# A convolution network's front on Trainium2: the shifted image's mean known early, shift and convolution tile by tile

## The chip, the cores and the metric

The kernel runs on the 8 cores of one Trainium2 chip, each with two of the 16 images. The metric is the time of one execution in microseconds on the device, that of the slowest core.

## The reference

The input is x of shape (16, 224, 224, 32). Four layers follow one another, each x = x + layer(gn(x)), where gn is a group norm over 16 groups of two channels and all pixels of an image. Layers 2 and 3 are spectral: a DCT over columns, a DFT over rows, 32 x 32 modes, a channel mix with given complex matrices R, the way back, and a 1 x 1 convolution beside it. Layers 0 and 1 are what is changed here:

```python
def _L0_conv_ref(x, W, b, y):          # x is gn(x)
    mean_feat = jnp.mean(x, axis=(1, 2))
    offsets = jnp.clip(mean_feat @ W + b, 0, 28).astype(jnp.int32)
    dy, dx = (offsets[:, 0], offsets[:, 1])
    ...
    return jnp.where(mask, gathered, 0)    # the image moved down by dy, right by dx

def _L1_conv_ref(x, W, b):             # x is gn(x + moved image)
    xq, wq = ste_sign(x), ste_sign(W)      # +1 or -1
    y = lax.conv_general_dilated(xq, wq.sum(axis=0), (1, 1), 'SAME', ...)   # 3 x 3
    return y + b.sum(axis=0)
```

## The kernel before

**Layout.** A core holds both images in SBUF (`image[0]`, `image[1]`). The 128 partitions are 4 row lanes times 32 channels, and each has 56 lines of 224 pixels. A tile, or unit, is 4 lines, 896 elements of a partition; an image has 14 (`UNITS`).

**Front.** SyncE loads image 0, then image 1 (the last four tiles of it after gathers). VectorE takes image 0's statistics as it lands (`means_0`), ScalarE those of image 1 (two passes per tile into `xsum` and `xsq`). A chain of small steps follows (`take_mean`, `take_var`, `scales`, `wish`, `offsets`), with tiny matmuls of TensorE between them (`shift_average` 0 to 2) that sum over partitions. It ends in `start[b]`, the address from which the moved image is read. GpSimd then issues 14 indirect DMAs (`gather`) that bring the moved image tile by tile from HBM into nine slots. For each tile VectorE masks the strip of the first 28 columns (`mask_shifted`, L910; five of image 1's on GpSimd, `mask_strip`, L365 and L367) and adds the tile, scaled, to the image (`add_shifted`, L934; the first two tiles line by line, L929). ScalarE lowers the part of the image that the moved one does not reach (`lower_strip`, `lower_rows`).

**Mean, signs, convolution.** Each of these adds also gives its sum. When all 14 are in, `center` sums them (L941), a matmul sums over partitions (`shift_average(b, 3)`, L429), and `centered` has the mean `m1`. `signs(c)` (L975) compares 8 lines and their neighbours with m1 and writes bf16 values for the convolution, three slots of chunks in turn; SyncE copies edges between partitions (`load_edges`). TensorE convolves unit by unit in phases 0 and 1, for images 0 and 1 (`conv_line`, L449, and `conv_edges`, L464 and L470) into two PSUM buffers. VectorE adds each unit to the image (`add`, L991).

**Spectra.** Behind each finished unit TensorE turns it (`turn`, L515), ScalarE copies it from PSUM (L703) and squares it for the next mean (`square`, L663), and TensorE takes the columns' DCT (`columns`, L527). `spectrum` and `mix` (L584) are the steps of the spectral layers, put between units by tables (`UNIT_SLOTS`, `pair_slots`). Phases 2 to 5 are the two spectral layers for the two images, in pairs of units. R's 16 sets per pass come by GpSimd's DMA (`load_r`) into slots that share memory with the gathers' slots.

**Order.** Each engine's program is one list, in the order of the loops; engines wait for one another by semaphores with counts. In phase 0 (u = 0 to 13) VectorE's list holds `take_var`, `scales`, `wish` and `offsets` of image 1 around units 0 and 1, and image 1's shift tiles two per unit from unit 4 (`SHIFT_TILES`), `center(1)` after unit 11.

## Time and profile before

| | us |
|---|---|
| median of 3 runs | 436.99 (434.92 to 442.62) |
| the profiled execution | 438.4 |
| its span on the slowest core (core 1) | 436.9 |
| spans of the 8 cores | 422.4 to 436.9 |
| TensorE busy on core 1 | 346.1 (79%) |
| VectorE, ScalarE, GpSimd busy | 263.2, 183.8, 84.2 |

The span runs from the first to the last instruction of a core. A kernel's time is that of its slowest core. Busy time of TensorE is that of its matmuls, whose ends are modelled.

### The profile page before, as it was taken

To read this page: it belongs to the slowest core of one execution; us is meant where nothing else is said; L and a number is where in the kernel's file an instruction comes from. 1 tells how busy PE (TensorE), PEld (TensorE's weight loads), DVE (VectorE), ACT (ScalarE), POOL (GpSimd) and SP (SyncE) were. 2 spreads that over 40 slices of the span, in tenths; PEclk is the share of its full clock that TensorE was granted. 3 is DMA by queue.
4 is the path that set the end of the run, shared out by engine and by line. 5 is a ranking of instruction groups with operands and counts; after the bars stand their busy time and mean duration, and the time that the engine had idled before them with its cause. 6 is when DMAs were issued, how large, how long until landed. Compare 5 with 4: busy or idle time off the path is not lost.

```text
span 436.9 us, 10119 instructions; the slowest of 8 cores (422.4 to 436.9 us)
## 1 busy us (share of the span) xinstructions
PE 346.1 (79%) x3688; PEld 205.7 (47%) x3688; DVE 263.2 (60%) x529; ACT 183.8 (42%) x368; POOL 84.2 (19%) x110
## 2 busy tenths in 40 slices
PE   0011006979889799999899999999999999979995
PEld 0011003425445455655555666655666564645552
DVE  2865796628996856645645534586334478464553
ACT  1019856348456437445256534456555433000000
POOL 9105800264610101321001103000203100200000
PEclk9999999979999899999889999999999999998998
DMA  7999996186602632986502726500726822892445
GB/s 198 326 325 327 313 290 187 24 282 184 191 2 67 215 104 81 295 262 203 188 1 56 231 77 211 203 2 1 210 83 186 298 86 85 255 373 85 159 198 234
DMA packets 21344, 77.50 MB, mean 177 GB/s; under 512 B 2864, under 2 KB 2992, under 8 KB 21296
## 3 DMA queue, kind: packets, MB, share of 16 engines
q0 software_dynamic: 11456, 46.41, 33.2%
q1 hardware_dynamic: 9840, 30.45, 20.9%
q8 instruction: 31, 0.51, 0.5%
q14 instruction: 17, 0.14, 0.1%
HBM read 60.73 MB, written 12.85 MB: 168 GB/s over the span
## 4 chain that ended last, share of the span: by engine, by line
PE 65%; DMA 10%; issue 8%; DVE 7%; ACT 4%; POOL 2%; SPq 2%; DVEq 1%; ACTq 0%; POOLq 0%
PE main L483 16%; PE turned L515 11%; PE main L449 6%; PE vps L527 6%; PE side L584 6%; DMA image<-in_x 5%; PE main L498 4%; PE main L464 3%; PE turned L483 3%; PE side L561 3%; PE side L568 3%; DMA ring<-in_R 3%; DMA ring<-in_x,start 2%; SPq L314 2%; POOL ring L353 2%
## 5 line engine op out<-in xcount | busy, mean ns | idle before, releaser
L703 ACT ACTIVATE tout<-turned 112x512 f32<-112x512 f32 x112 | 61.3, 594 | 99.1 <-PE turned L515 92.7
L483 PE MATMUL main<-image,wnorm 128*128 128x448 f32 x188 | 82.1, 576 | 0.1
L384 POOL DMA_DIRECT2D ring<-in_R x52 | 28.0, 540 | 215.8 <-PE side L584 174.8
L515 PE MATMUL turned<-slate,image 128*112 128x128 f32 x448 | 61.6, 280 | 5.7 <-DVE image L991 3.8
L515 PEld LDWEIGHTS turned<-slate,image 128*112 128x112 f32 x448 | 48.2, 135 | 21.5 <-issue 20.9
L663 ACT ACTIVATE junk<-image,nk 128x896 bf16<-128x896 f32 x56 | 58.0, 1038 | 0.1
L483 PEld LDWEIGHTS main<-image,wnorm 128*128 128x128 f32 x188 | 35.7, 199 | 35.5 <-issue 35.4
L991 DVE SCALAR_TENSOR_TENSOR image<-main,cbias,image 128x896 f32<-128x896 f32 x28 | 32.1, 1148 | 22.6 <-PE main L470 13.6
L527 PE MATMUL vps<-tout,slate 112*32 112x128 f32 x896 | 39.4, 282 | 4.1 <-issue 3.6
L994 DVE SCALAR_TENSOR_TENSOR image<-main,image 128x896 f32<-128x896 f32 x28 | 29.7, 1089 | 21.2 <-PE main L498 19.4
L353 POOL DMA_INDIRECT ring<-in_x,start x19 | 21.9, 1155 | 59.5 <-DVE start L899 53.4
L449 PE MATMUL main<-conv_in,cfull 128*128 128x448 bf16 x120 | 29.4, 388 | 2.1 <-DVE conv_in L975 2.1
L1000 DVE SCALAR_TENSOR_TENSOR image<-main,image 128x896 f32<-128x896 f32 x19 | 20.3, 1086 | 17.2 <-PE main L498 11.0
L527 PEld LDWEIGHTS vps<-tout,slate 112*32 112x32 f32 x896 | 23.1, 110 | 15.9 <-issue 15.8
L584 PE MATMUL side<-ring,stat 128*32 128x128 f32 x736 | 28.1, 276 | 1.8 <-ACT stat L729 1.5
L1068 DVE TENSOR_TENSOR wide<-side,slate 128x512 f32<-128x512 f32 x14 | 9.7, 689 | 31.1 <-PE side L584 31.1
L663 ACT ACTIVATE junk<-image 128x896 bf16<-128x896 f32 x14 | 13.1, 938 | 27.0 <-DMA image<-in_x 27.0
L422 PE MATMUL side<-mv,searly 128*128 128x1 f32 x4 | 1.1, 348 | 28.8 <-DVEq L833 28.6
L584 PEld LDWEIGHTS side<-ring,stat 128*32 128x32 f32 x736 | 18.8, 109 | 8.9 <-issue 8.9
L429 PE MATMUL side<-sm,searly 128*128 128x1 f32 x4 | 0.9, 297 | 27.2 <-DVE sm L941 27.2
L830 DVE BATCH_NORM_STATS2 mixed<-image 128x6 f32<-128x448 f32 x28 | 16.0, 618 | 10.0 <-DMA image<-in_x 9.8
L729 ACT ACTIVATE stat<-wide,gscale 32x256 f32<-32x256 f32 x32 | 14.4, 497 | 13.2 <-DVEq L1044 13.0
(174 smaller groups left out, 520.7 us busy)
## 6 DMA issues: line engine op xcount, KB each, us to landing
ring<-in_R POOLq DMA_DIRECT2D x52, 512.0 KB, 5.9
image<-in_x SPq DMA_DIRECT2D x28, 448.0 KB, 12.8
out<-image SPq DMA_DIRECT2D x28, 448.0 KB, 2.9
conv_in<-in_R POOLq DMA_DIRECT2D x12, 512.0 KB, 7.5
conv_in<-conv_in SPq DMA_DIRECT2D x20, 114.0 KB
shared<-shared SPq DMA_DIRECT2D x8, 114.0 KB
slate<-in_late SPq DMA_DIRECT2D x1, 660.0 KB, 7.3
shared<-in_L_conv_W SPq DMA_DIRECT2D x1, 576.0 KB, 17.4
```

Source lines behind the costliest of these rows:

```text
L353: pool.indirect_dma_start(out=moved[at % SHIFT_RING], out_offset=None, in_=x_gather, in_offset=bass.IndirectOffsetOnAxis(ap=start[b][:, 0: ...
L384: nc.gpsimd.dma_start(rbuf[slot], ins["R"][k // 2, :, s]).then_inc(r_in[slot], 16)
L449: nc.tensor.matmul(banks[:, h, 0:PAIR], cfull[:, tap, :], sign_line(c, UL * n + 2 * h, tap), start=(tap == 0), stop=False, skip_group_chec ...
L483: nc.tensor.matmul(banks[:, h, 0:PAIR], wnorm[b][:], image[b][:, first:first + PAIR], start=True, stop=False, skip_group_check=True)
L515: last = nc.tensor.transpose(turned[0:HALF, h, P * l:P * (l + 1)], image[b][:, first:first + HALF], con["k_ident"])
L527: last = nc.tensor.matmul(vps[32 * l:32 * l + 32, P * g:P * (g + 1)], con["k_dctj"][:, h, :], tout[u % TOUT][:, h, P * l:P * (l + 1)], sta ...
L584: last = nc.tensor.matmul(to[32 * g:32 * g + 32, P * (s % 4):P * (s % 4 + 1)], stat[:, part, s, g, :], rset[r_slot(at)][:, g, part, :], st ...
L663: nc.scalar.activation(junk[taken[0] % 2][:], view, func, accum_out=total, **scale_bias).then_inc(junk_done, 1)
L703: nc.scalar.activation(tout[u % TOUT][:, h, :], turned[0:HALF, h, :], ACT.Copy).then_inc(a_copied, 1)
L991: nc.vector.scalar_tensor_tensor(out=here, in0=banks, scalar=cbias[b][:], in1=here, op0=ALU.add, op1=ALU.add, accum_out=csum[ph][:, n:n + ...
L994: nc.vector.scalar_tensor_tensor(out=here, in0=banks, scalar=0.0, in1=here, op0=ALU.max, op1=ALU.add, accum_out=csum[ph][:, n:n + 1]).then ...
L1000: nc.vector.scalar_tensor_tensor(out=here, in0=banks, scalar=0.0, in1=here, op0=ALU.max, op1=ALU.add).then_inc(main_added, 1)
```

## The change

The mean of the shifted sum is computed before any gather lands. The moved image is the image without its last dy rows and dx columns, so the sum of what it brings is the image's sum less sums over a region. GpSimd folds the last 7 lines (28 rows) and the last 28 columns (`sum_last_rows`, `sum_last_cols`); `outside` on VectorE selects by the offsets and combines. `center` and the adds' own sums go. Tiles 12 and 13 are loaded first (`X_ORDER`).

Shift, signs and convolution then run tile by tile: three shift tiles before `signs(0)`, two more before `signs(1)`, then tile u + 5 in unit u, over both images. Gathers run in the order of tiles into 11 slots (3 from tile 22 on). GpSimd masks every tile but the first two of each image, two gathers behind the issue, and adds the biases of the lowered strip, for image 1 also those of the first two tiles; ScalarE keeps image 0's first two tiles. Image 1's chain moves from units 0 and 1 to units 6 to 10 (`CHAIN_AT`). Six tiles of image 1 are loaded after edges of the first chunks, and half of its sums are taken by ScalarE in units 0 to 6, with the squares of units 0 to 12 after them, two per unit. The first five sets of R are loaded at gather 21, the sixth and later ones behind all gathers.

In the later phases `columns(u - 3)` goes between the two turns, two of ScalarE's eight scalings go to VectorE, rows are turned earlier, and R's sets are spread otherwise in phase 4. The program's SBUF for DMA descriptors is 8192 bytes.

```diff
-SHIFT_UNITS = tuple(range(2, 8)) + (0, 1) + tuple(range(8, UNITS))
-ROW_TILES = (6, 7)
-POOL_MASKS = (3, 5, 9, 11, 13)
-MASK_LAG = 3
+SHIFT_TILES = NB * UNITS
+ROW_UNITS = 2
+MASK_LAG = 2
 R_ALIAS = 4
-SHIFT_RING = RING + 3
-MATRICES_AFTER = 8
-X1_AHEAD = 10
-LOWER_AT = 2
+MOVED = 11
+LAST_MOVED = 3
+X_ORDER = (12, 13) + tuple(range(12))
+X1_AHEAD = 8
+X1_SUMS_AHEAD = 7
+LOWER_AFTER = 4
+CHAIN_AT = 7
+TILES_AHEAD = 5
+LAST_ROWS = MAXOFF // QG
+TAIL = LINES - LAST_ROWS
...
+        def moved_slot(at):
+            return at % MOVED if at < 2 * MOVED else MOVED - LAST_MOVED + (at - 2 * MOVED) % LAST_MOVED
+        def moved_before(at):
+            return max((a for a in range(at) if moved_slot(a) == moved_slot(at)), default=None)
+        def moved_gathers(at):
+            return sum(moved_slot(a) == moved_slot(at) for a in range(at + 1))
+        def masks_done(at):
+            return sum(a % UNITS >= ROW_UNITS for a in range(at + 1))
...
-            for n in range(UNITS):
+            for n in X_ORDER:
                 load_x(0, n)
-            for n in range(UNITS):
-                if n == 3:
-                    sp.dma_start(wraw, ins["L1_conv_W"].rearrange("p (m t c) -> p m t c", m=4, c=C)).then_inc(w_in, 16)
-                if n >= X1_AHEAD:
-                    sp.wait_ge(gathered[n % SHIFT_RING], 16 * (n // SHIFT_RING + 1))
+            sp.dma_start(wraw, ins["L1_conv_W"].rearrange("p (m t c) -> p m t c", m=4, c=C)).then_inc(w_in, 16)
+            for n in X_ORDER[0:X1_AHEAD]:
                 load_x(1, n)
             sp.dma_start(packed["late"][:], ins["late"]).then_inc(late_in, 16)
             for c in range(NB * CHUNKS):
                 load_edges(c)
+                for n in X_ORDER[X1_AHEAD + 2 * c:X1_AHEAD + 2 * c + 2]:
+                    load_x(1, n)
...
-            def gather(b, j):
-                at = UNITS * b + j
-                if at >= SHIFT_RING:
-                    pool.wait_ge(shift_added, at - SHIFT_RING + 1)
+            def gather(at):
+                before = moved_before(at)
+                if before is not None:
+                    pool.wait_ge(shift_added, before + 1)
                 pool.indirect_dma_start(
-                    out=moved[at % SHIFT_RING], out_offset=None, in_=x_gather,
-                    in_offset=bass.IndirectOffsetOnAxis(ap=start[b][:, 0:1], axis=0),
-                    element_offset=UN * SHIFT_UNITS[j]).then_inc(gathered[at % SHIFT_RING], 16)
-            def mask_strip(j):
-                at = UNITS + j
-                pool.wait_ge(gathered[at % SHIFT_RING], 16 * (at // SHIFT_RING + 1))
-                if j == POOL_MASKS[0]:
-                    pool.wait_ge(masks_ready, NB)
-                strip = moved[at % SHIFT_RING].rearrange("p (l q) -> p l q", q=SIZE)[:, :, 0:MAXOFF]
-                nc.gpsimd.tensor_scalar(strip, strip, nmean[1][:], None, ALU.add).then_inc(mean_taken, 1)
-                pool.wait_ge(mean_taken, POOL_MASKS.index(j) + 1)
-                nc.gpsimd.tensor_tensor(strip, strip, cm[:].unsqueeze(1).to_broadcast([P, UL, MAXOFF]),
+                    out=moved[moved_slot(at)], out_offset=None, in_=x_gather,
+                    in_offset=bass.IndirectOffsetOnAxis(ap=start[at // UNITS][:, 0:1], axis=0),
+                    element_offset=UN * (at % UNITS)).then_inc(gathered[moved_slot(at)], 16)
+            def mask_strip(at):
+                pool.wait_ge(gathered[moved_slot(at)], 16 * moved_gathers(at))
+                strip = moved[moved_slot(at)].rearrange("p (l q) -> p l q", q=SIZE)[:, :, 0:MAXOFF]
...
+            def bias_strip(b):
+                first = UL * ROW_UNITS
+                strip = image[b][:, SIZE * first:].rearrange("p (l q) -> p l q", q=SIZE)[:, :, 0:MAXOFF]
+                nc.gpsimd.tensor_tensor(strip, strip, colbias[b][:].unsqueeze(1).to_broadcast([P, LINES - first, MAXOFF]),
+                                        ALU.add).then_inc(strip_biased, 1)
+            def bias_rows():
+                lines = UL * ROW_UNITS
+                rows = image[1][:, 0:SIZE * lines].rearrange("p (l q) -> p l q", q=SIZE)
+                nc.gpsimd.tensor_scalar(rows[:, :, 0:MAXOFF], rows[:, :, 0:MAXOFF], nbias[1][:], None, ALU.add)
+                nc.gpsimd.tensor_tensor(rows[:, :, MAXOFF:], rows[:, :, MAXOFF:],
+                                        rowbias[:].unsqueeze(2).to_broadcast([P, lines, SIZE - MAXOFF]),
+                                        ALU.add).then_inc(rows_biased, 1)
...
+            def sum_last_cols(b):
+                for n in range(UNITS):
+                    pool.wait_ge(x_in[b][n], 16)
+                cols = image[b][:, :].rearrange("p (a l q) -> p a l q", a=2, q=SIZE)[:, :, :, SIZE - MAXOFF:]
+                half = moved[MOVED - 2][:, 0:LINES // 2 * MAXOFF].rearrange("p (a l s) -> p a l s", a=2, s=MAXOFF)
+                quarter = moved[MOVED - 1][:, 0:LINES // 4 * MAXOFF].rearrange("p (a l s) -> p a l s", a=2, s=MAXOFF)
+                fold(half.rearrange("p a l s -> p (a l) s"), cols[:, 0], cols[:, 1])
+                fold(quarter.rearrange("p a l s -> p (a l) s"), half[:, 0], half[:, 1])
+                fold(lastcol[b], quarter[:, 0], quarter[:, 1])
+                pool.sem_inc(regions_ready, 1)
...
-                elif at < SETS:
-                    pool.wait_ge(main_full, UNITS + max(1, s))
+                elif at < RING:
+                    pool.wait_ge(shift_added, 1 + max(a for a in range(SHIFT_TILES) if moved_slot(a) == (s if s < 5 else 8)))
                 else:
                     pool.wait_ge(main_full, 2 * UNITS)
...
+            sum_last_rows(0)
+            sum_last_cols(0)
+            sum_last_rows(1)
             pool.wait_ge(start_ready, 1)
-            for j in range(UNITS):
-                gather(0, j)
+            for at in range(UNITS):
+                gather(at)
+                if at == 3:
+                    pool.wait_ge(masks_ready, 1)
+                    bias_strip(0)
+                if at - MASK_LAG >= ROW_UNITS:
+                    mask_strip(at - MASK_LAG)
+            for at in range(UNITS - MASK_LAG, UNITS):
+                mask_strip(at)
+            pool.wait_ge(shift_added, MOVED)
+            sum_last_cols(1)
             pool.wait_ge(start_ready, 2)
-            for j in range(UNITS + MASK_LAG):
-                if j < UNITS:
-                    gather(1, j)
-                if j - MASK_LAG in POOL_MASKS:
-                    mask_strip(j - MASK_LAG)
+            for at in range(UNITS, SHIFT_TILES):
+                gather(at)
+                if at == UNITS:
+                    pool.wait_ge(masks_ready, 2)
+                    bias_rows()
+                if at == UNITS + 2:
+                    bias_strip(1)
+                if at - MASK_LAG >= UNITS + ROW_UNITS:
+                    mask_strip(at - MASK_LAG)
+                if at == 2 * MOVED - 1:
+                    for s in range(RING - 1):
+                        load_r(0, s)
+            for at in range(SHIFT_TILES - MASK_LAG, SHIFT_TILES):
+                mask_strip(at)
             for k in range(4):
-                for s in range(SETS):
+                for s in range(RING - 1 if k == 0 else 0, SETS):
                     load_r(k, s)
...
-                    if u == 0:
+                    if u == CHAIN_AT:
                         shift_average(1, 0)
                     conv_edges(ph, s)
-                    if u == 0:
+                    if u == CHAIN_AT:
                         shift_average(1, 1)
-                    if u == CENTER_AT:
-                        shift_average(1, 3)
                     first, second, third = UNIT_SLOTS.get(u, ((), (), ()))
                     for i in first:
                         spectrum(0, i)
                     if u >= 1 and u != UNITS:
                         turn(u - 1)
-                    if u == 1:
+                    if u == CHAIN_AT + 1:
                         shift_average(1, 2)
+                    if u == CHAIN_AT + 2:
+                        shift_average(1, 3)
...
-                    if u == 2 * UNITS:
-                        columns(u - 2)
-                    elif turns and pair != 1:
-                        columns(u - 3)
                     for k, i in after_inverse:
                         spectrum(k, i)
                     if turns and u != 2 * UNITS:
                         turn(u - 2)
                     for k, i in between_turns:
                         spectrum(k, i)
+                    if turns and u != 2 * UNITS and pair != 1:
+                        columns(u - 3)
                     if turns:
                         turn(u - 1)
+                    if u == 2 * UNITS:
+                        columns(u - 2)
...
+            def sum_x1(i):
+                n = X_ORDER[i]
+                cols = image[1][:, UN * n:UN * (n + 1)]
+                act.wait_ge(x_in[1][n], 16)
+                take(cols, ACT.Copy, {}, xsum[:, n:n + 1])
+                if i == 0:
+                    act.wait_ge(junk_done, 1)
+                    nc.scalar.activation(nx[:], xsum[:, n:n + 1], ACT.Copy, scale=-1.0 / UN).then_inc(nx_ready, 1)
+                    act.wait_ge(nx_ready, 1)
+                take(cols, ACT.Square, {"bias": nx[:]}, xsq[:, n:n + 1])
...
-                for quad in range(4):
+                for quad in range(1, 4):
...
+            def outside(b):
+                wish_y, wish_x = sm[:, 12:13], sm[:, 13:14]
+                dve.wait_ge(regions_ready, b + 1)
+                last = con["k_lastc"].unsqueeze(1).to_broadcast([P, LAST_ROWS, MAXOFF])
+                tail = image[b][:, SIZE * TAIL:].rearrange("p (l q) -> p l q", q=SIZE)[:, :, SIZE - MAXOFF:]
+                nc.vector.tensor_scalar(sm[:, 34:35], sm[:, 20:21], float(LINES - 8), sm[:, 0:1], ALU.add, ALU.mult)
+                nc.vector.scalar_tensor_tensor(out=sm[:, 38:39], in0=nbias[b][:], scalar=2.0, in1=sm[:, 0:1],
+                                               op0=ALU.mult, op1=ALU.add)
+                nc.vector.tensor_scalar(sm[:, 39:40], lin[b][:, 0:1], -1.0 / NPIX, None, ALU.mult)
+                link(nc.vector.scalar_tensor_tensor(out=corner, in0=last, scalar=wish_x, in1=tail, op0=ALU.is_le, op1=ALU.mult))
+                link(nc.vector.scalar_tensor_tensor(out=lastcol[b], in0=last, scalar=wish_x, in1=lastcol[b],
+                                                    op0=ALU.is_le, op1=ALU.mult, accum_out=sm[:, 32:33]))
+                link(nc.vector.tensor_tensor(corner, lastrow[b], corner, ALU.subtract))
+                link(nc.vector.tensor_reduce(sm[:, 40:40 + LAST_ROWS], corner, AX.X, ALU.add))
+                link(nc.vector.scalar_tensor_tensor(out=lastrow[b][:, 0, 0:LAST_ROWS], in0=con["k_lastr"], scalar=wish_y,
+                                                    in1=sm[:, 40:40 + LAST_ROWS], op0=ALU.is_le, op1=ALU.mult,
+                                                    accum_out=sm[:, 33:34]))
+                link(nc.vector.tensor_scalar(sm[:, 35:36], sm[:, 15:16], float(SIZE - MAXOFF), sm[:, 34:35], ALU.add, ALU.mult))
+                nc.vector.scalar_tensor_tensor(out=sm[:, 8:9], in0=sm[:, 32:33], scalar=sm[:, 33:34], in1=sm[:, 35:36],
+                                               op0=ALU.add, op1=ALU.add).then_inc(mean_in, 1)
...
+                dve.wait_ge(shift_added, UNITS * b + min(2 * ch + 3, UNITS))
...
             means_0()
             dve.wait_ge(early_in, 16)
             take_mean(use_shift(0, 0), 2)
-            guess_1()
+            weight_signs()
             take_var(use_shift(0, 1))
+            weight_halves()
             scales(0)
+            weight_sums()
             wish(0)
             offsets(0)
-            conv_weights()
-            for j in range(UNITS):
-                add_shifted(0, j)
-                if j == 0:
-                    conv_bias()
-            center(0)
+            weight_taps()
+            outside(0)
+            conv_bias()
+            add_shifted(0)
             centered(0)
+            conv_biases(0)
             dve.wait_ge(cleared, 1)
+            add_shifted(1)
+            add_shifted(2)
             signs(0)
-            conv_biases(0)
+            add_shifted(3)
+            add_shifted(4)
             signs(1)
-            signs(2)
-            means_1()
-            take_mean(use_shift(1, 0), 2)
             for ph in range(2):
                 for s in range(UNITS):
                     u = UNITS * ph + s
-                    if u == 0:
+                    if u % 2 == 1 and u + TILES_AHEAD < SHIFT_TILES:
+                        add_shifted(u + TILES_AHEAD)
+                    if u == CHAIN_AT:
+                        take_mean(use_shift(1, 0), 2)
                         take_var(use_shift(1, 1))
-                    if u == 1:
+                    add(ph, s)
+                    if u == CHAIN_AT:
+                        scales(1)
+                    if u == CHAIN_AT - 1:
+                        means_1()
+                    if u == CHAIN_AT + 1:
                         wish(1)
                         offsets(1)
-                    add(ph, s)
-                    if u == 0:
-                        scales(1)
+                    if u % 2 == 0 and u + TILES_AHEAD < SHIFT_TILES:
+                        add_shifted(u + TILES_AHEAD)
+                    if u == CHAIN_AT + 1:
+                        outside(1)
+                    if u == CHAIN_AT + 3:
+                        centered(1)
+                        conv_biases(1)
+                    if u == UNITS:
+                        turn_rows(0, 0)
                     if u == UNITS + 1:
                         means_of(0)
-                        turn_rows(0, 0)
                     if u == UNITS + 2:
                         take_mean(use_spec(0, MEAN), 1)
+                        take_var(use_spec(0, VAR))
                         turn_rows(0, 1)
-                        take_var(use_spec(0, VAR))
+                    if u == UNITS + 3:
                         layer_scales(0)
-                    if u == UNITS + 3:
                         take_rows(0, 0)
...
-    nc = bass.Bass("TRN2", target_bir_lowering=False)
+    nc = bass.Bass("TRN2", target_bir_lowering=False, dynamic_dma_scratch_size=8192)
...
```

## Rows read from the trace of the kernel before

**Rows 1.** The list of cores: span and mean granted clock.
```profile
core 1: 436.9 us, clock 0.973
...
core 6: 422.4 us, clock 0.992
```

**Rows 2.** Timeline of TensorE, core 1: start us, length us, operation, idle before.
```profile
67.16 0.56 PE L429 MATMUL side<-sm,searly 128*128 128x1 f32 x2 [26.14 <-DVE sm L941]
69.80 4.64 PE L449 MATMUL main<-conv_in,cfull 128*128 128x448 bf16 x12 [2.08 <-DVE conv_in L975]
...
104.67 1.33 PE L449 MATMUL main<-conv_in,cfull 128*128 128x448 bf16 x6
...
108.20 1.33 PE L449 MATMUL main<-conv_in,cfull 128*128 128x448 bf16 x6
...
150.44 0.56 PE L552 MATMUL side<-sm,searly 128*128 128x1 f32 x2 [2.49 <-DVE sm L862]
150.86 2.40 PE L449 MATMUL main<-shared,cfull 128*128 128x448 bf16 x6
```

**Rows 3.** What TensorE waited for, 216 to 437 us: total, times, longest.
```profile
PE vps L584 <- DMA ring<-in_R: 2.2, 2, 1.7
...
PE side L584 <- ACT stat L729: 1.5, 2, 0.8
```

**Rows 4.** Busy time by stretch, core 1, with granted clock, DMA share, GB/s.
```profile
43.00:55.00 12.00, 0.00 (x0) 0.00 (x0) 9.00 (x21) 10.40 (x24) 9.84 (x9) 1.00 0.98 311
104.00:118.00 14.00, 13.26 (x162) 6.91 (x160) 14.00 (x33) 8.91 (x17) 8.63 (x9) 1.00 0.61 177
148.00:160.00 12.00, 9.56 (x71) 4.67 (x72) 7.62 (x15) 3.60 (x8) 0.53 (x1) 0.86 0.37 107
```

**Rows 5.** Timeline of VectorE, core 1.
```profile
35.58 0.16 DVE L899 TENSOR_TENSOR start<-sm 128x1 int32<-128x1 f32 x1
...
43.45 0.34 DVE L910 SCALAR_TENSOR_TENSOR ring<-ring,nmean,cm 128x112 f32<-128x112 f32 x1 [3.67 <-DMA ring<-in_x,start]
...
45.39 1.16 DVE L934 SCALAR_TENSOR_TENSOR image<-ring,lin,image 128x896 f32<-128x896 f32 x1
...
68.25 1.40 DVE L975 TENSOR_SCALAR conv_in<-image,m 128x1792 bf16<-128x1792 f32 x2 [0.27 <-DVE m L946]
...
78.04 1.15 DVE L991 SCALAR_TENSOR_TENSOR image<-main,cbias,image 128x896 f32<-128x896 f32 x1 [0.37 <-DVE sm L867]
...
95.88 1.15 DVE L991 SCALAR_TENSOR_TENSOR image<-main,cbias,image 128x896 f32<-128x896 f32 x1 [8.16 <-remote]
...
141.16 1.15 DVE L991 SCALAR_TENSOR_TENSOR image<-main,cbias,image 128x896 f32<-128x896 f32 x1 [2.38 <-PE main L470]
```

**Rows 6.** Timeline of GpSimd, core 1.
```profile
8.76 3.52 POOL L389 MEMSET stat<- 128x4096 f32 x1
...
96.54 0.42 POOL L367 TENSOR_TENSOR ubuf<-ubuf,cm 128x112 f32<-128x112 f32 x1
...
112.44 1.53 POOL L365 TENSOR_SCALAR ring<-ring,nmean 128x112 f32<-128x112 f32 x1
...
114.84 1.64 POOL L353 DMA_INDIRECT ring<-in_x,start  x1 [0.22 <-issue]
...
120.14 0.72 POOL L365 TENSOR_SCALAR ring<-ring,nmean 128x112 f32<-128x112 f32 x1 [2.24 <-DMA ring<-in_x,start]
```

**Rows 7.** Timeline of ScalarE, core 1.
```profile
36.48 2.88 ACT L681 ACTIVATE image<-image,rowbias 128x196 f32<-128x196 f32 x8
...
56.40 0.63 ACT L692 ACTIVATE cfull<-shared 32x96 bf16<-32x96 f32 x3 [3.00 <-issue]
```

**Rows 8.** The page's costliest groups: busy us, mean ns, idle before.
```profile
L703 ACT ACTIVATE tout<-turned 112x512 f32<-112x512 f32 x112 | 61.3, 594 | 99.1 <-PE turned L515 92.7
...
L663 ACT ACTIVATE junk<-image,nk 128x896 bf16<-128x896 f32 x56 | 58.0, 1038 | 0.1
```

**Rows 9.** The page's DMA issues: KB each, median us to landing.
```profile
image<-in_x SPq DMA_DIRECT2D x28, 448.0 KB, 12.8
```

195 lines of the change are left out of this document (105 added, 90 removed).

## The prediction, made before the change was run

> **What bounds the kernel now.** I read the list of cores first. The slowest core needs 436.9 us, the fastest 422.4 us [rows 1]: the kernel ends with its slowest core, and 14.5 us are not in the work but in what each core meets. The profiled execution took 438.4 us, 1.5 us more than that span and 1.4 us more than the median of the runs, 437.0 us.
>
> Then the timeline of TensorE, to see when it starts. Before its first convolution matmul at 69.80 us lies a wait of 26.1 us, and it ends on VectorE's sum over the added tiles (L941) [rows 2]. After that TensorE is nearly always at work: of the 220 us after 216 us, its waits on other engines sum to 5.7 us, the two largest kinds being 2.2 us on DMA and 1.5 us on ScalarE [rows 3]. So the kernel is two parts: 70 us in which TensorE has nothing to do, and 367 us of TensorE's chain. Whatever starts the chain earlier is worth its full length, if the chain doesn't stretch.
>
> Third, what makes the first part long. The DMA engines are full in it (98% at 311 GB/s from 43 to 55 us [rows 4]). The chain in it [rows 5]: start index at 35.58, first gathered tile masked at 43.45, one tile after another added (1.15 us each) until all 14 are in, sum, mean, signs at 68.25, TensorE at 69.80. The convolution needs signs of (tile - mean), so it needs the mean of the whole shifted sum, and so all 14 gathers.
>
> Fourth, units 0 to 13 (image 0's convolution). In full flow a unit takes 108.20 - 104.67 = 3.53 us of TensorE [rows 2]. The phase takes 141.16 - 78.04 = 63.1 us from the first add to that of unit 14 [rows 5], instead of 14 x 3.53 = 49.4. 8.2 us of it are one wait of VectorE at 95.88, released by something outside these engines, while the gathers of image 1 run; and from 104 to 118 us VectorE is busy 14.00 of 14.00 us [rows 4], with adds, shift tiles and signs: there VectorE sets the pace.
>
> **The change, part by part.**
>
> *The mean ahead of the gathers.* Shifted image's sum = sum of the image less its last rows and columns, so m1 no longer waits for tiles. Added on GpSimd: three folds over 784, 392 and 196 elements for rows and again for columns, before the gathers. The price of a GpSimd two-input element isn't shown; bounds are 0.42 us / 112 = 3.8 ns from a strip multiply with all its fixed cost, and 3.52 us / 4096 = 0.86 ns from a memset without input [rows 6]. I take 2 ns, between them: 1372 elements are 2.7 us (1.2 to 5.2). x is there at about 26 us (its last statistics are followed by the start at 35.58), so columns end at 29 to 31.5 us, image 1's rows at 32 to 37: hidden, or 1 us late at the upper bound. Added on VectorE: outside(), nine small linked operations at about 0.34 us (the price of the 112-element strip [rows 5]) = 3.1 us, behind the start index. They end near 41 us, and the first gather lands at 43.4: nothing. The weights' steps are only moved into waits of the same chain; I allow 0.3 us.
>
> The Trainium skill (GPSIMD Engine Reference, 3.1 Elementwise) gives 4497 ns for 2048 elements of a two-input add, 2.2 ns each. By that page the folds cost 3.0 us and stay hidden too.
>
> *Convolution after three tiles.* signs(0) waits for tiles 0 to 2 instead of 14. Tile 0 lands at 43.4; its strip (0.34) and four row operations (1.5) end at 45.3; m1 and the two biases 0.6; tile 1, again in rows, 1.8; tile 2, 1.1; signs 1.4 [rows 5]: 50.2 us. Beside it GpSimd, from 36: four gathers (at most 1.64 each [rows 6], 42.6), bias_strip (1344 elements: 2.7 us, bounds 1.2 to 5.1), one gather, mask of tile 2: 47.5 (49.9 at most): hidden, or 1.7 us late at the bound. ScalarE, from 30: five of image 1's pieces, each two passes of about 1.04 us [rows 8], row biases 2.9 us, then the matrices, whose instructions already had a gap of 3.0 us that ends on nothing but issue [rows 7]: 47 to 51. So TensorE starts at 51 (50 to 54) instead of 69.8: **18.8 us earlier**.
>
> *Phase 0 as a pipeline.* Add of unit 0: convolution lines 4.6, as in the first unit of before, and edges at two thirds of a unit's lines at low clock (2.40), 1.6 [rows 2]: 57.2. (Before, add 0 was 8.2 us behind the start, as image 1's mean chain stood in between.) Units 1 to 3 at low clock and full: 11 us. Units 4 to 6: 3 x 3.53. So add 6 is at 78.8. There image 1's chain now stands, CHAIN_AT = 7:
> - unit 7: the means wait for ScalarE's last sums of image 1: after the add of unit 6 come turn 1.1, its copy (0.59 each half), a sum and a square of 1.04 [rows 8], then six linked steps of VectorE, 1.8. TensorE has 3.0 us of its own (turn, columns, lines), so it waits 3.2 us, and 1.1 us more for the second average, behind two shift tiles.
> - units 8 and 9: on VectorE stand add, wish and offsets (3.5), tile 13 (1.1), outside (3.1); TensorE reaches the fourth average 3.9 us before.
> - tile 14: its gather can start only at offsets(1), and VectorE has it ahead of add 9. Behind it on GpSimd stand bias_rows (1792 elements, 3.6 us; bounds 1.5 and 6.8) and bias_strip. A gather alone lands 120.14 - 116.5 = 3.6 us behind its issue of 1.64 [rows 6], 5.3 in all. That makes add 9 to 11 late by 1 us (up to 4).
>
> Sum of stalls 9.2 us. The clock is a second price: after the 2.5 us wait at 150.44 six line matmuls took 2.40 us, where 1.33 is the warm value, the granted clock being 0.86 on average from 148 to 160 us, part of that stretch at 1.2 GHz [rows 2, 4]. At some 2 us per long wait, and two such waits: 4 us. Then 57.2 + 11 + 10.6 + 7 x 3.53 + 9.2 + 6.1 (double lines of unit 14, as from 135.0 to 141.2 before) - 0.5 for work inside the waits = 118.3 + 4 = 122 to 127, by whether the VectorE load binds. It does: adds 16, tiles 17, signs 10, chain and outside 10 us = 53 in 14 units, 3.8 each, over 3.53: I take 127. Before it was 141.2 on the slowest core, and 8.2 us less, 133, without the one long wait. **Gain 6 to 14, I take 10 us** for the slowest core: tile by tile the gathers come in smaller bursts (three in flight), but TensorE now fetches its first instructions while x, gathers and late constants fill the DMA engines, so I keep half of the wait.
>
> *Phase 1.* Tiles 19 to 27 come into units 14 to 22: 9 x 1.15 = 10.4 us of VectorE beside TensorE's 5 us units: covered. Not covered is the start: turn_rows(0, 0), two tiles and both adds now stand ahead of means_of(0), some 3.4 us more than before, less the 2.5 us wait that stood at 150.44 [rows 2]: +2.2. R's set 5 waits in GpSimd's queue behind the last gathers and masks, until tile 25 is in (unit 20); it lands about when it is needed: 0 to +2, I take +0.3.
>
> *Phases 2 to 5.* columns() goes between the two turns, two of eight scalings go from ScalarE to VectorE, rows are turned earlier, R's sets are spread. All these can only take from the 5.7 us of waits: 0 to -4, I take -2 [rows 3]. SBUF for descriptors is now 8192 bytes: GpSimd has at most six loads open; I take nothing. If it holds loads back, phase 2's set matmuls wait.
>
> **Sum**: 436.9 - 10 + 2.5 - 2 = 427.4, outside +1.5 = 428.9 against 438.4 profiled; against the median that is **427.5 us**.
>
> **The rivals.**
> - *Smooth* (chance 0.22): the spread of cores came from the bursts of gathers. Then all end as the best did: the 8.2 us wait is gone whole, 4 us more; and if the chain's waits keep the clock, 4 again: 419.5, range 414 to 423. For it: the fastest core's 422.4 us. Against it: DMA is as full as before until 60 us.
> - *Eaten* (0.25): the start is earlier by 18.8, but the first units meet late instruction fetches and image 1's chain stands in the middle of TensorE's work. With another stall of 8.2 us and the upper bounds of GpSimd's work in the chain (3), less the part hidden (3): 435.5, range 430 to 441.
> - *Lag* (0.10), the other side: GpSimd may issue gather n+1 only when tile n-2 has landed and is masked. Three tiles then take landing + 1.64 + 0.5 us. With a landing of 5 us that is 2.4 us per tile, under 3.53. From 8.5 us of landing on it is the bound. x's loads had a median of 12.8 us in full DMA queues [rows 9]: 5.0 us per tile, over 23 tiles +33 us, less 9 that the chain waits absorb: 451. Against it: only image 0's first tiles meet a full queue.
> - *Two engines in each other's way* (0.08): one strip operation of GpSimd took 1.53 us at 112.44 and 0.72 at 120.14 [rows 6], and in the first case VectorE was busy throughout [rows 4]. Now every tile from the third on has its strip on GpSimd while VectorE adds tiles. At twice its price a strip costs 0.5 us more per tile, under the pace; bias_rows and bias_strip doubled (3.6 + 2.7), two thirds of it covered by tile 14's landing, put 2 us on image 1's chain, and VectorE's operations, stretched by a tenth while it sets the pace (53 us), 5 us more: 434.5, range 432 to 438. Against it: the other strips here took 0.42 to 0.72. The Trainium skill (Advanced Engine Details and Errata, GPSIMD Details) says that GpSimd shares a read and a write interface with VectorE and conflicts with its instructions with two SBUF inputs; a shift tile is such an instruction, and by that page this case is the rule.
> - *No earlier start*: matrices or first tiles later than 60 us: no row speaks for it; in Eaten.
>
> **How the numbers follow.** Forecast 0.35, covering 423 to 432; Smooth 0.22; Eaten 0.25; Two engines 0.08; Lag 0.10. A change under about 2%, 428.3 to 445.7 us, can't be told from none. Faster: 0.22 + 0.23 of the forecast = 0.45. Slower: most of Lag, 0.09. Within: 0.46. Range for 8 in 10: 415 to 441, from the middle of Smooth's range to the end of Eaten.
>
> **What would show it.** First convolution matmul at 50 to 54 us. No wait of 26 us before the fourth average, but waits of 3 and 4 us around units 7 and 9. Add of unit 14 near 127. Gathers of image 0 about 2 us apart, VectorE's waits on them under 1 us each. Phase 1 two us longer. I am wrong if VectorE waits on gathers or masks in every unit (Lag), if the start isn't near 51, or if TensorE's waits in phase 0 sum to more than 15 us.

## The result, and the profile after

The changed kernel takes **444.55 us** (median of 20 runs, 442.78 to 448.69) where the kernel before took 438.24 beside it (20 runs, 434.57 to 454.65). The ratio is 1.0176 [1.0153, 1.0199]: slower by 1.8%. A second time, on another chip, it was 1.0220 [1.0146, 1.0294]. Medians are over all runs; ratios leave out runs in which one die of the chip was disturbed (e8 and e15 below keep three runs each), and since the profiled execution of the kernel before had its cores 0 to 3 disturbed, its cores 4 to 7 also stand by themselves below. I had forecast 427.5 us, range 415 to 441.

The profiled execution has its slowest core at 443.0 us [rows 1 for before].
```profile
core 1: 435.6 us, clock 0.963
...
core 6: 443.0 us, clock 0.951
core 7: 431.5 us, clock 0.968
```
Seven of the eight spans grew (core 1, the slowest of before, is 1.3 us shorter), the mean went from 429.3 to 437.4 us, and the granted clock fell on each core. So this is no matter of one unlucky core, and stages can be compared as means over eight. I cut each core's timeline at its first convolution matmul (TensorE), at the adds of units 0 to 14 (VectorE) and at the first matmul of phase 2 (TensorE). Every kernel of this study stands here, the experiments told below with it (e15 is e8's kernel again):
```
us, mean of 8 cores     start  to add 6  add 6-8  add 8-13  13-14  14-phase 2  phases 2-5   span
before                   69.6    33.4      9.6      17.5     6.1      65.1       228.0     429.3
before, cores 4 to 7     68.5    31.3      9.4      17.5     6.1      65.5       227.5     425.8
changed                  56.2    29.5     15.4      30.5     6.6      75.0       224.3     437.4
changed, other chip (e9) 55.4    30.4     15.0      30.9     6.1      75.1       224.2     437.1
e1  biases on ScalarE    52.5    28.7     15.6      25.5     5.9      76.4       225.4     430.0
e2  biases in pieces     53.9    29.4     15.4      29.3     5.8      75.4       223.7     432.8
e3  x later              55.5    27.8     15.9      30.3     6.2      74.8       224.1     434.6
e4  4th average later    55.3    29.6     15.1      30.9     6.1      74.5       224.2     435.8
e5  order in unit 9      55.3    30.0     15.1      29.7     6.1      74.7       223.7     434.6
e6  turn_rows back       55.4    30.3     15.3      30.7     6.2      76.4       223.6     437.9
e7  R set 5 early        55.5    29.2     15.1      30.3     6.0      78.0       224.1     438.2
e8  late edits alone     68.5    32.6      9.4      17.5     6.1      65.8       224.7     424.6
e10 without late edits   55.4    30.2     15.1      30.2     6.2      74.3       225.3     436.7
e11 no tiles 19-27       55.1    30.6     15.2      30.3     6.1      66.5       223.9     427.9
e12 combination          51.8    32.8     17.1      23.7     5.5      76.2       224.9     432.0
e13 e1, 12 tiles out     52.7    29.9     13.4      24.2     6.1      77.1       224.4     427.9
e14 e1, unit 9, folds    51.5    28.3     17.3      23.7     5.4      76.8       224.9     427.9
```
The change starts the convolution 13.4 us earlier and saves 3.9 up to add 6 and 3.7 in phases 2 to 5: 21.0 us. It gives back 5.8 between adds 6 and 8, 13.0 between 8 and 13, 0.5 behind, and 9.9 in phase 1: 29.2. The difference is the 8.1 us of the spans. Against cores 4 to 7 of before, less is saved (12.3, 1.8 and 3.2) and as much lost (6.0, 13.0, 0.5 and 9.5), so there the spans are 11.6 us apart. Little was lost by waiting for gathers (VectorE's waits on image 1's masked tiles are 0.6 us on core 1); the losses lie where image 1's chain now stands, and in phase 1.

TensorE's waits on core 1, first from 50 to 136 us (total, times, longest). Before, waits on image 1's chain cost the same core 1.3 us behind its first convolution matmul:
```profile
PE main L544 <- DVE conv_in L1097: 11.0, 1, 11.0
PE side L524 <- DVE sm L1028: 6.4, 1, 6.4
PE main L559 <- DMA conv_in<-conv_in: 4.2, 2, 2.7
PE side L517 <- DVEq L959: 2.9, 1, 2.9
PE turned L610 <- DVE image L1113: 2.1, 2, 1.2
PE side L520 <- DVE sm L967: 1.9, 1, 1.9
```
The first line is the wait of 26.1 us of before [rows 2], now 11.0. L517, L520 and L524 are image 1's first, second and fourth average, in units 7 to 9: 11.2 us in which TensorE stands in the middle of its work. They also cost clock: between adds 6 and 8 the granted clock of core 1 (third column from the end) was 0.78 and between 8 and 13 it was 0.89, where both were 1.00 before.
```profile
85.20:100.41 15.21, 10.40 (x91) 5.80 (x89) 8.30 (x25) 6.81 (x15) 1.56 (x2) 0.78 0.07 17
100.41:130.16 29.75, 20.69 (x216) 11.02 (x215) 27.69 (x58) 16.10 (x31) 21.32 (x20) 0.89 0.54 158
```
TensorE's timeline shows six line matmuls of 2.42 us behind the longest wait, where 1.33 is the warm price [rows 2], with the engine at its lower level (1.2 GHz):
```profile
103.98 1.08 PE L610 MATMUL turned<-slate,image 128*112 128x128 f32 x8
111.48 0.56 PE L524 MATMUL side<-sm,searly 128*128 128x1 f32 x2 [6.42 <-DVE sm L1028]
111.97 1.08 PE L622 MATMUL vps<-tout,slate 112*32 112x128 f32 x16
112.98 2.42 PE L544 MATMUL main<-shared,cfull 128*128 128x448 bf16 x6
```

**Why that wait is so long** stands in the timelines of VectorE and GpSimd side by side (start, length). VectorE, core 1:
```profile
105.76 0.42 DVE L1020 SCALAR_TENSOR_TENSOR rowspec<-searly,sm,rowspec 128x196 f32<-128x196 f32 x1
...
106.29 3.60 DVE L1022 TENSOR_TENSOR mixed<-rowspec,mixed 128x196 f32<-128x196 f32 x1
110.00 0.36 DVE L1023 TENSOR_REDUCE sm<-mixed 128x7 f32<-128x196 f32 x1
...
111.25 0.33 DVE L1036 SCALAR_TENSOR_TENSOR ring<-ring,nmean,cm 128x112 f32<-128x112 f32 x1
111.76 4.76 DVE L1052 SCALAR_TENSOR_TENSOR image<-ring,rowlin,image 128x224 f32<-128x224 f32 x4 [0.17 <-DVE ring L1036]
116.44 1.14 DVE L1113 SCALAR_TENSOR_TENSOR image<-main,cbias,image 128x896 f32<-128x896 f32 x1
```
GpSimd, core 1:
```profile
104.31 1.62 POOL L383 DMA_INDIRECT ring<-in_x,start  x1 [17.41 <-DVE rowlin L1007]
105.97 0.92 POOL L406 TENSOR_SCALAR image<-image,nbias 128x224 f32<-128x224 f32 x1
106.88 2.79 POOL L407 TENSOR_TENSOR image<-image,rowbias 128x1568 f32<-128x1568 f32 x1
...
112.12 3.05 POOL L399 TENSOR_TENSOR image<-image,colbias 128x1344 f32<-128x1344 f32 x1
```
L1022 works on 196 elements and took 3.60 us; for image 0 the same line took 0.36. It ends at 109.89, 0.2 us after GpSimd's bias_rows (106.88 + 2.79 = 109.67), whose one-input part was running when it began. On all eight cores it took 3.60 or 3.61 us. L1052, four row operations, took 4.76 us instead of 1.54, and GpSimd's bias_strip lies within it. Both VectorE operations read two tensors of SBUF. **The reading, which e1 tests: a long GpSimd operation holds such an operation of VectorE until it is done.** It happens three times: the third is the strip of image 0's first tile, at 44.44, and that one is on the way to the start:
```profile
44.44 3.63 DVE L1036 SCALAR_TENSOR_TENSOR ring<-ring,nmean,cm 128x112 f32<-128x112 f32 x1 [0.27 <-DMA ring<-in_x,start]
48.24 1.89 DVE L1052 SCALAR_TENSOR_TENSOR image<-ring,rowlin,image 128x224 f32<-128x224 f32 x4 [0.17 <-DVE ring L1036]
```
against [rows 5], where it took 0.34, and beside it on GpSimd
```profile
44.88 3.05 POOL L399 TENSOR_TENSOR image<-image,colbias 128x1344 f32<-128x1344 f32 x1
```

**Phase 1**: VectorE's timeline from the add of unit 14, core 1.
```profile
136.29 1.15 DVE L1113 SCALAR_TENSOR_TENSOR image<-main,cbias,image 128x896 f32<-128x896 f32 x1 [3.67 <-PE main L565]
...
137.37 1.15 DVE L1059 SCALAR_TENSOR_TENSOR image<-ring,lin,image 128x896 f32<-128x896 f32 x1
138.43 1.98 DVE L1139 STREAM_TRANSPOSE ubuf<-rowspec 128x1024 f32<-128x1024 f32 x1
140.98 1.15 DVE L1059 SCALAR_TENSOR_TENSOR image<-moved,lin,image 128x896 f32<-128x896 f32 x1 [0.57 <-POOL moved L392]
142.04 1.15 DVE L1113 SCALAR_TENSOR_TENSOR image<-main,cbias,image 128x896 f32<-128x896 f32 x1
```
Only then come the means of image 0 (143.12 to 144.72). In the kernel before, the second add came directly behind the first, which began at 141.16 [rows 5]:
```profile
142.23 1.15 DVE L991 SCALAR_TENSOR_TENSOR image<-main,cbias,image 128x896 f32<-128x896 f32 x1
```
In the changed kernel TensorE waits for the means, then for the second moment, and works on at 1.2 GHz:
```profile
144.97 0.56 PE L644 MATMUL side<-mv,searly 128*128 128x1 f32 x2 [3.69 <-DVEq L959]
...
149.47 0.56 PE L647 MATMUL side<-sm,searly 128*128 128x1 f32 x2 [1.13 <-DVE sm L967]
149.89 2.40 PE L544 MATMUL main<-shared,cfull 128*128 128x448 bf16 x6
```
The granted clock (third column from the end) was 0.70 and 0.79 here. Before, the whole layer start met one such stretch, 0.86 [rows 4]:
```profile
140.00:150.00 10.00, 5.18 (x45) 3.44 (x43) 7.58 (x17) 3.09 (x6) 2.88 (x5) 0.70 0.40 117
150.00:160.00 10.00, 10.00 (x73) 4.76 (x70) 7.37 (x11) 2.47 (x6) 2.20 (x4) 0.79 0.30 93
```

### The profile page after: what moved, and what is told of

Same layout as the page of the kernel before. It is cut to its first block, busy times and chain, and to the rows that moved or that the text cites. A ratio compares the mean times of both kernels' runs of the same rounds, so it can differ in the third digit from the quotient of the medians.

```text
span 443.0 us, 10194 instructions; the slowest of 8 cores (431.5 to 443.0 us)
## 1 busy us (share of the span) xinstructions
PE 346.0 (78%) x3688; PEld 207.6 (47%) x3688; DVE 280.1 (63%) x500; ACT 175.0 (40%) x352; POOL 118.9 (27%) x140
## 4 chain that ended last, share of the span: by engine, by line
PE 57%; DVE 16%; DMA 12%; issue 7%; ACT 3%; SPq 3%; DVEq 1%; POOL 0%; ACTq 0%; POOLq 0%
PE main L578 14%; PE turned L610 10%; PE side L679 6%; PE main L544 5%; PE vps L622 5%; DMA image<-in_x 5%; PE main L593 4%; DMA conv_in<-conv_in 3%; PE turned L578 3%; PE main L559 3%; PE side L663 3%; PE side L656 3%; DVE image L1059 2%; DVE stat L1175 2%; SPq L345 2%
## 5 line engine op out<-in xcount | busy, mean ns | idle before, releaser
L578 PE MATMUL main<-image,wnorm 128*128 128x448 f32 x188 | 77.9, 551 | 0.1
L610 PE MATMUL turned<-slate,image 128*112 128x128 f32 x448 | 64.7, 291 | 3.2 <-DVE image L1113 3.2
L610 PEld LDWEIGHTS turned<-slate,image 128*112 128x112 f32 x448 | 51.2, 141 | 18.8 <-issue 18.4
L1113 DVE SCALAR_TENSOR_TENSOR image<-main,cbias,image 128x896 f32<-128x896 f32 x28 | 32.1, 1146 | 27.3 <-PE main L565 26.1
L578 PEld LDWEIGHTS main<-image,wnorm 128*128 128x128 f32 x188 | 33.8, 189 | 33.1 <-issue 32.9
L544 PE MATMUL main<-conv_in,cfull 128*128 128x448 bf16 x120 | 30.3, 397 | 11.1 <-DVE conv_in L1097 11.1
L622 PE MATMUL vps<-tout,slate 112*32 112x128 f32 x896 | 37.9, 289 | 0.5 <-ACT tout L811 0.5
L383 POOL DMA_INDIRECT ring<-in_x,start x14 | 16.7, 1194 | 38.5 <-DVE rowlin L1007 17.6
L517 PE MATMUL side<-mv,searly 128*128 128x1 f32 x4 | 1.1, 348 | 32.4 <-DVEq L944 29.5
L544 PEld LDWEIGHTS main<-conv_in,cfull 128*128 128x128 bf16 x120 | 11.5, 106 | 26.0 <-issue 19.9
L559 PE MATMUL main<-conv_in,cedge 32*32 32x448 bf16 x120 | 16.1, 382 | 6.3 <-DMA conv_in<-conv_in 6.3
```

The source lines that it names most:

```text
L544: nc.tensor.matmul(banks[:, h, 0:PAIR], cfull[:, tap, :], sign_line(c, UL * n + 2 * h, tap), start=(tap == 0), stop=False, skip_group_chec ...
L559: nc.tensor.matmul(banks[low, h, 0:PAIR], cedge[rows, tap, :], moving, start=False, stop=(tap == 2), skip_group_check=True)
L578: nc.tensor.matmul(banks[:, h, 0:PAIR], wnorm[b][:], image[b][:, first:first + PAIR], start=True, stop=False, skip_group_check=True)
L610: last = nc.tensor.transpose(turned[0:HALF, h, P * l:P * (l + 1)], image[b][:, first:first + HALF], con["k_ident"])
L622: last = nc.tensor.matmul(vps[32 * l:32 * l + 32, P * g:P * (g + 1)], con["k_dctj"][:, h, :], tout[u % TOUT][:, h, P * l:P * (l + 1)], sta ...
L1113: nc.vector.scalar_tensor_tensor(out=here, in0=banks, scalar=cbias[b][:], in1=here, op0=ALU.add, op1=ALU.add, accum_out=csum[ph][:, n:n + ...
```

## The experiments

Each ratio is to the kernel before, run on the same chip in the same stretch.

**e1 and e2: is it GpSimd's long operations?** In e1 the bias additions of both images go to ScalarE, as in the kernel before, and GpSimd takes the mean off each strip in a short operation of its own.
```
             for at in range(UNITS):
                 gather(at)
-                if at == 3:
-                    bias_strip(0)
 ...
+            if u == CHAIN_AT + 1:            # ScalarE
+                lower_strip(1); lower_rows(1, 0); lower_rows(1, 1)
```


> Changed kernel with the strip and row biases of the lowered part back on ScalarE, as before; GpSimd takes mean and mask of a strip in two small operations. Nothing of the computation is left out. Theory A (a GpSimd operation with two inputs holds VectorE's operations with two SBUF inputs until it ends): the strip mask of the first tile falls from 3.54 us to about 0.35, the four row operations of tile 14 from 4.78 to 1.5; the start of the convolution moves from 56.5 to about 53, and the kernel gains 5 to 9 us (435 to 439). Rival B (these long operations are no hold but a late gather or a slow DMA write): they stay as long, and the time stays at 444 within 1.

In e2 they stay on GpSimd, cut into six and four pieces.
```
+                for l in range(0, LINES - first, 8):
+                    piece = strip[:, l:l + 8, :]
```


> Changed kernel with GpSimd's three bias operations cut into pieces (6 pieces of 224 elements for each strip, 4 of 392 for the rows), same work. Theory A in its strict form: a VectorE operation waits only for the piece that runs, so the held operations fall from 3.5 us to about 1, and the kernel gains 2 to 5 us. If the hold lasts as long as GpSimd has such operations in a row, they stay at 3.5 or get longer and the time stays or grows by up to 1 us. Rival B: no change at all.

e1: 437.82 us, ratio 1.0098 [1.0055, 1.0141]. e2: 438.53 us, 1.0096 [1.0049, 1.0143]. Held against 1.0176, e1 is worth 0.8%, 3.4 us; held against the second measurement, 1.0220, 1.2%. The mean of its spans is 7.4 us less. VectorE's timeline of e1, core 1, has the three held operations at their own price:
```profile
43.07 0.34 DVE L1039 SCALAR_TENSOR_TENSOR ring<-ring,nmean,cm 128x112 f32<-128x112 f32 x1 [0.27 <-DMA ring<-in_x,start]
...
101.19 0.36 DVE L1025 TENSOR_TENSOR mixed<-rowspec,mixed 128x196 f32<-128x196 f32 x1
...
105.07 1.54 DVE L1052 SCALAR_TENSOR_TENSOR image<-ring,rowlin,image 128x224 f32<-128x224 f32 x4 [0.17 <-DVE ring L1039]
```
3.60 has become 0.36, 3.63 has become 0.34, and 4.76 has become 1.54. The start is 3.7 us earlier, adds 8 to 13 are 5.0 us closer. So the hold is shown, and its size. Cutting the operations helped in part: the strip of the first tile took 0.58, and tile 14's four row operations 2.95. But in unit 9 of e2 VectorE's operation on 196 elements took 4.03 us, through the whole series of GpSimd's pieces; it was not let in between two of them. The time of the slowest core came out as in e1, though the mean of the spans is 2.8 us longer than there. VectorE of e2, core 1:
```profile
104.28 4.03 DVE L1025 TENSOR_TENSOR mixed<-rowspec,mixed 128x196 f32<-128x196 f32 x1
```
GpSimd of e2, core 1:
```profile
103.97 0.93 POOL L408 TENSOR_SCALAR image<-image,nbias 128x224 f32<-128x224 f32 x1
104.88 3.22 POOL L410 TENSOR_TENSOR image<-image,rowbias 128x392 f32<-128x392 f32 x4
```

**e3 and e4: the loads of x, and the place of the fourth average.**
```
-                for n in X_ORDER[X1_AHEAD + 2 * c:X1_AHEAD + 2 * c + 2]:
+                for n in {1: X_ORDER[8:10], 2: X_ORDER[10:14]}.get(c, ()):    # e3
-                    if u == CHAIN_AT + 2:
+                    if u == CHAIN_AT + 3:                                     # e4
                         shift_average(1, 3)
```


> Changed kernel with image 1's last six tiles loaded one chunk of edges later (two after chunk 1, four after chunk 2, none after chunk 0). Theory C (the edges of chunk 1 queue behind two x tiles on the same queue): TensorE's 3.4 us wait for edges near 66 us goes, its clock stays up, units 2 and 3 are 4 to 6 us earlier; what is left at the end is 2 to 5 us, if ScalarE's last sums of image 1 are not later by as much. Rival D (edges wait for the gathers, not for x): the wait stays, time 444 within 1.

> Changed kernel with TensorE's fourth average of image 1 one unit later (unit 10 for unit 9), all else the same. Theory E (image 1's chain stands in TensorE's list before VectorE can have it): TensorE's 6.5 us wait in unit 9 goes, and with it the low clock behind it; but VectorE has tile 14 and its chain before it anyway, so the kernel gains at most 3 us. Rival F (VectorE is the bound in units 8 to 11): TensorE waits as long at the next turn or line, gain under 1 us.

e3: 441.20 us, 1.0167 [1.0037, 1.0296]; the stretch to add 6 is 1.7 us shorter, the rest as it was. e4: 442.67 us, 1.0195 [1.0076, 1.0314], adds 8 to 13 at 30.9. The fourth average alone gains nothing: the add of unit 9 still stood behind tile 14 in VectorE's queue.

**e5: the order in unit 9.** The sums outside go ahead of tile 13, the add of unit 9 ahead of tile 14, and the fourth average to unit 10 as in e4.
```
-    if u % 2 == 1 and u + TILES_AHEAD < SHIFT_TILES:
+    if u % 2 == 1 and u != CHAIN_AT + 2 and u + TILES_AHEAD < SHIFT_TILES:
         add_shifted(u + TILES_AHEAD)
```


> The changed kernel, with three places of image 1's chain moved: in unit 8 the sums outside the shifted region stand ahead of tile 13; the first shift tile of image 1 (tile 14) stands behind the add of unit 9 instead of ahead of it; TensorE's fourth average of image 1 stands in unit 10 instead of 9. The distance from the add of unit 8 to that of unit 9 is 16.0 us in the changed kernel on its core 1 and 3.5 to 4 in the kernel before. Theory A (what holds unit 9 is VectorE's queue: the chain's last link and a tile whose gather has not landed yet, ahead of an add that is ready): units 8 to 9 come within 6 us, the add of unit 14 comes 5 to 9 us earlier, and the kernel gains 5 to 8 us on the changed one, ratio to the kernel before 0.997 to 1.005. Theory B (VectorE's work in units 8 to 13 is the bound, whatever its order): the stall moves to units 10 to 12, the add of unit 14 comes within 2 us of where it was, ratio 1.012 to 1.02. Moving the average alone gained nothing (ratio 1.0195).

440.79 us, 1.0102 [1.0033, 1.0170]; but adds 8 to 13 are at 29.7 us, 0.8 less than 30.5, and the mean span 434.6. My theory A failed in its number: the stall moved by a unit. On core 1 the add of unit 9 came 10.4 us behind that of unit 8 instead of 16.0, but that of unit 10 came 7.6 behind it instead of 2.7. In e14, without GpSimd's bias additions, the same order (and the row sums moved) makes 23.7 out of e1's 25.5.

**e6 and e7: two small suspects of phase 1.**
```
-                    if u == UNITS:
-                        turn_rows(0, 0)
                     if u == UNITS + 1:
                         means_of(0)
+                        turn_rows(0, 0)           # e6
-LAST_MOVED = 3
+LAST_MOVED = 2                                   # e7, and set 5 loaded with 0 to 4
```


> The changed kernel, but turn_rows(0, 0) stands behind means_of(0) again, as in the kernel before. Theory A (the wait of 3.7 us of TensorE on the means in unit 15 is partly this transposition): the wait shrinks from 3.7 to 2.5 us, and the cold clock behind it stays; gain 1 to 2 us, ratio 1.013 to 1.016. Theory B (it is ScalarE's last square of image 0 on which the means wait, so the transposition was hidden there): nothing, ratio 1.017 to 1.02.

> The changed kernel, but R's set 5 of the first layer is loaded with sets 0 to 4, ahead of the last gathers of image 1; those then share two places in the ring instead of three. Theory A (set 5 behind the last gathers and masks is what TensorE waits for near 187 us, 1.7 to 4.1 us): that wait is gone, gain 2 to 4 us, ratio 1.008 to 1.013. Theory B (two places are too few for the last gathers, so VectorE waits for tiles in units 19 to 22 instead): no gain, or up to 3 us slower, ratio 1.017 to 1.025.

e6: 443.96 us, 1.0178 [1.0085, 1.0270], nothing. Moving turn_rows is not what makes phase 1 longer. e7: 444.58 us, 1.0183 [1.0131, 1.0234], and phase 1 grew to 78.0 us. It did not take the waits on R away, so it does not price them: TensorE's waits on R's sets in this phase (mean of the cores) are 0.4 us before, 2.3 in the changed kernel and 4.0 in e7, and VectorE waited 2.4 us for a masked tile, where 0.6 (core 1). So about 1.9 us of the longer phase are waits on R, 4.1 us in one piece on core 6, the slowest.

**e8 and e10: the late edits, alone and left out.** e8 is the kernel before with columns() between the turns, two scalings on VectorE, rows turned earlier and R's sets spread; e10 is the changed kernel without them.
```
+                for k, i in between_turns:
+                    spectrum(k, i)
+                if turns and u != 2 * UNITS and pair != 1:
+                    columns(u - 3)
 ...
-                for quad in range(4):
+                for quad in range(1, 4):
```


> The kernel before with only the late edits of the change: columns between the turns, two of eight scalings on VectorE, rows turned earlier, other waits in turn_rows, R's sets spread over other pairs; the mean, the gathers and phases 0 and 1 as before. I forecast -2 us for it (0 to -4). Theory A: 434.6 of before becomes 431 to 434, ratio 0.991 to 0.999, and phases 2 to 5 of the slowest core take 2 to 5 us less, since on the changed kernel they took 223.8 to 225.2 us against 224.9 to 230.2. Theory B (the late edits cost as much as they gain, and the difference is the spread of cores): ratio 0.999 to 1.003.

> The changed kernel with all its late edits undone (columns, scalings, turned rows, waits and R's sets as in the kernel before): the new mean, the gathers and the pipeline of phases 0 and 1 alone. The late edits alone gave 0.984. Theory A (the parts add up: the late edits are worth the 3.7 us by which phases 2 to 5 are shorter on the mean of the cores, and some evenness between cores): this is 4 to 7 us slower than the changed kernel, ratio to before 1.027 to 1.035, with phases 2 to 5 at 228 us. Theory B (the late edits only pay where phase 1 is as before): within 2 us of the changed kernel, ratio 1.015 to 1.022.

e8: 429.43 us beside 436.86 of before, **0.9839 [0.9772, 0.9905]**. It beats both kernels, and by more than my theory A had. e10: 444.84 us, 1.0263 [1.0189, 1.0337], beside e9, the changed kernel again:

> The changed kernel as it stands, on the same chip and beside the same runs of the kernel before as the three that follow, so that they can be held against it. Expected: ratio 1.0176 as measured before, within 1.012 to 1.023.

443.11 us, 1.0220 [1.0146, 1.0294]. So the late edits are worth 1.6% on the kernel before and 0.4% on the changed one, less than half the width of either interval. Whether the parts add up is not settled: 1.0263 times 0.984 is 1.010, where the whole is 1.018 to 1.022, but the intervals of four runs reach that far. The table shows that the early part has phases 2 to 5 at 225.3 us already without the late edits, where the kernel before had 228.0 (224.8 to 230.4 by core), and e8 has 224.7. Why the early part should shorten phases that it doesn't touch stays open.

**e11: VectorE's tiles in phase 1.**
```
+                    if at > UNITS + TILES_AHEAD - 1:
+                        dve.sem_inc(shift_added, 1)
+                        return
```


> The changed kernel, but VectorE leaves out the addition of image 1's shift tiles 19 to 27 (its output then lacks the shift there); gathers, masks, queues and signals are as they were. Phase 1, from the add of unit 14 to the first matmul of phase 2, takes 75.0 us on the mean of the cores against 65.1 in the kernel before. Theory A (the nine tiles in VectorE's queue, 10.4 us, are what makes phase 1 longer, by the waits in units 15, 17 and 21 and the slow clock behind them): phase 1 falls to 65 to 68 us and the kernel gains 7 to 10 us, ratio 0.995 to 1.003. Theory B (the gathers, masks and R's set behind them make it longer, not the arithmetic of VectorE): phase 1 stays at 72 to 76 us, ratio 1.01 or more. In my prediction these tiles were covered, at a cost of nothing.

434.42 us, 1.0016 [0.9984, 1.0047]: theory A to the number. Phase 1 takes 66.5 us instead of 75.1. Nine operations of 1.15 us, 10.4 us of VectorE, cost 8.6 us of the phase. About half of that is idle time of TensorE and half is slower work: on the mean of the cores its idle time in the phase fell from 10.9 to 6.3 us and its busy time from 64.1 to 60.2, as the granted clock rose (0.93 to 1.00 on core 1). The waits on R fell with them, from 2.3 to 0.9 us. The waits of TensorE on core 1 in that stretch, against 3.69 and 1.13 above:
```profile
PE side L647 <- DVE sm L967: 1.4, 1, 1.4
PE side L679 <- DMA ring<-in_R: 1.4, 2, 0.8
PE side L679 <- DVEq L1191: 1.3, 1, 1.3
PE turned L610 <- DVE image L1116: 1.0, 1, 1.0
PE side L644 <- DVEq L959: 0.9, 1, 0.9
```

**e12: what the runs pointed to, in one kernel.** e1, e3, e5, e6, tile 20 behind the means, and image 1's row sums behind image 0's gathers (`sum_last_rows(1)` moved down).

> The changed kernel with what the runs and their traces point to: the bias additions of both images on ScalarE and only short operations on GpSimd; unit 9's add ahead of tile 14 and the fourth average in unit 10; image 1's row sums behind the gathers of image 0; turn_rows(0, 0) and tile 20 behind the means of image 0; the last six tiles of image 1 loaded later. Theory A (the holds of VectorE by long GpSimd operations and the order of VectorE's queue add up to most of the loss): start near 51.5, from the add of unit 8 to 13 about 20 us instead of 30.5, phase 1 at 72, and the whole 422 to 428, ratio 0.968 to 0.985, at least as fast as the late edits alone. Theory B (VectorE has too much to do in units 8 to 18, the stalls only move): 8 to 13 stays at 24 to 26 us, phase 1 at 75, ratio 0.995 to 1.01.

437.59 us, 1.0080 [1.0039, 1.0121], inside theory B's range. The start came to 51.8 and adds 8 to 13 to 23.7, but phase 1 stayed at 76.2, and the stretch from the start to add 8 grew by 5.6 us against e1. On core 5 two waits show it: 3.9 us for the edges' DMA at 81 us, 3.7 for the means of image 1.
```profile
81.10 0.56 PE L557 MATMUL main<-conv_in,cedge 32*32 32x448 bf16 x2 [3.90 <-DMA conv_in<-conv_in]
89.89 0.35 PE L515 MATMUL side<-mv,searly 128*128 128x1 f32 x2 [3.72 <-DVEq L962]
```

**e13 and e14: load or chain in phase 0?** The cut of e13 stands in the branch for whole tiles, so 12 additions are left out, and tiles 14 and 15, added line by line, stay.
```
+                    if TILES_AHEAD <= at < UNITS + TILES_AHEAD:      # e13, on e1
+                        dve.sem_inc(shift_added, 1)
+                        return
```


> The changed kernel with the bias additions on ScalarE (as in e1), and VectorE leaves out the addition of shift tiles 5 to 18, which stand in units 0 to 13 (its output lacks the shift there); gathers, masks and signals stay. With the bias additions moved alone, adds 6 to 8 were 15.6 us apart and adds 8 to 13 25.5 us, on the mean of the cores, against 9.6 and 17.5 in the kernel before. Theory A (image 1's chain of averages in the middle of TensorE's work is what is left: means behind ScalarE's last sums, root, wish, offsets, sums outside, and a gather ahead of tile 14): 6 to 8 stays at 13 to 15.5 and 8 to 13 at 22 to 25; gain under 4 us on e1, ratio 1.00 to 1.008. Theory B (VectorE's load of 14 tiles, 16 us, is the bound, as it was for tiles 19 to 27 in phase 1): 6 to 8 falls to 11 to 12, 8 to 13 to 18 to 20, gain 8 to 12 us, ratio 0.98 to 0.99.

> The changed kernel with the bias additions on ScalarE, unit 9's add ahead of tile 14 with the fourth average in unit 10, and image 1's row sums behind the gathers of image 0; loads, phase 1 and R as in the changed kernel. Theory A: start near 52, 8 to 13 at 23.7 us as in the combination tried before, phases else as in e1, so 2 us less than e1: ratio 1.000 to 1.006. Theory B (what unit 9 gains is lost behind it): as e1, 1.006 to 1.014.

e13: 434.54 us, 1.0024 [0.9997, 1.0051]. With these 12 additions gone, 13.8 us of VectorE, adds 6 to 8 fall from 15.6 to 13.4 only and 8 to 13 from 25.5 to 24.2. That is theory A: in phase 0 most of the loss is the latency of image 1's chain with tile 14, not the load. TensorE's waits of e13, core 1, still hold L515 3.0, L518 0.4 and L522 2.1, the three averages. e14: 434.54 us, 1.0010 [0.9976, 1.0043], its theory A: about 2% better than the changed kernel and even with the kernel before. Its adds 6 to 8 are at 17.3, 1.7 more than in e1: the row sums that I moved there (81.36 to 85.11 us on GpSimd, core 1) push image 1's column sums behind them (86.10 to 91.05, where e1 had 82.28 to 86.01), and these hold VectorE once more, in its tiles and in the second moment, on which TensorE waits 3.65 us. VectorE, where two such tiles took 2.40 in e1:
```profile
85.64 3.80 DVE L1059 SCALAR_TENSOR_TENSOR image<-ring,lin,image 128x896 f32<-128x896 f32 x2 [0.33 <-DVE mv L960]
```

**e15: the late edits again**, in five rounds.

> The kernel before with only the late edits, once more and in more rounds. It gave 0.984 [0.977, 0.991]. Theory A (the late edits are a gain where the rest is as before): 0.98 to 0.992. Theory B (that was a chance of four runs): 0.993 to 1.003.

0.9883 [0.9814, 0.9951], theory A: the gain of e8 is confirmed. The three numbers to keep are 1.0176 for the whole change, 1.0263 for its early part, 0.984 and 0.988 for its late part.

## Why the prediction was wrong, step by step

**What bounds the kernel.** Right: TensorE's chain was idle for 70 us, and starting it earlier is worth the length. "If the chain doesn't stretch" was the condition, and it stretched by more than the gain: 13.4 us earlier, 21.6 us longer (29.2 less the 7.6 saved in other stretches).

**The mean ahead of the gathers.** The folds' price was nearly right: 784 elements took 1.85 us, 2.4 ns each, for my 2, and a set of three folds 3.5 us for my 2.7. Hidden they were not. VectorE's first sum over 576 weights, which reads two tensors, took 2.30 us beside image 1's row folds and 0.76 in e12, where these are moved. The start index came at 39.1 us on the mean of the cores (38.2 in e9, the same kernel), against 35.2 before and 36.7 in e12: +3.1 to +4.0 where I had +0.3, of which 1.5 to 2.4 go with image 1's row folds; what the rest is, no run separates. The nine linked operations were hidden, as forecast: they end at 44.1, and the first tile's strip begins at 44.44.
```profile
32.23 2.30 DVE L917 TENSOR_TENSOR shared<-shared 128x576 f32<-128x576 f32 x1 [0.29 <-DVE sm L972]
```

**TensorE's start at 51.** Wrong: 56.2. Most of the 5.2 us is the held strip: it took 3.5 us on the mean of the cores instead of 0.34, 3.2 us more. The late start index shows at the first strip as 1.4 us: it began at 44.8 on the mean for my 43.4. I had costed bias_strip at 2.7 us of GpSimd (3.05) and called it hidden, since I looked only at GpSimd's own deadline. Without the bias additions e1 starts at 52.5, and with the row sums moved as well e14 starts at 51.5.

**Phase 0, 127 us at add 14.** Wrong: 138.2 on the mean of the cores, 141.3 on core 6, the slowest. 5.2 us are the late start, 6.0 a longer way from it: 82.0 us for my 76. I had image 1's chain at the right place, units 7 to 9, and its first average nearly to the number (2.9 for 3.2). The terms mis-sized are the fourth average, put at 3.9 us (6.4 on core 1), and above all tile 14 with bias_rows and bias_strip, put at 1 us (up to 4): together they made unit 9's add come 16.0 us behind unit 8's, where 3.5 to 4 is the pace, and 5.0 us of it go with GpSimd's two operations (e1). That "the VectorE load binds" was the wrong reason: e13 takes away 13.8 us of that load and gains 3.5. What is left over the kernel before, 3.8 us between adds 6 and 8 and 6.7 between 8 and 13, I put down to the chain, tile 14 and the lower clock behind their waits; the three averages alone are 5.5 us of waits on core 1, and the parts were not separated further. Before, the chain's sums and means lay inside the 26 us in which TensorE had nothing to do, and its later links beside the first units cost TensorE 1.3 us of waits. The change took that cover away. Not in the forecast either were the edges' DMAs, 4.2 us of waits on core 1. And 4 of my 10 us of gain were half of the 8.2 us wait at 95.88: such a wait stood on cores 0 to 3 only (3.0 to 8.2 us). Cores 4 to 7, without it, reached add 14 at 132.8, the 133 that I had worked out without the wait; against them the changed kernel is 5.4 us late there, not 2.0.

**Phase 1, +2.5.** This step failed as clearly: +9.9. "9 x 1.15 = 10.4 us of VectorE beside TensorE's 5 us units: covered." VectorE is 73% busy there (core 1, 140 to 210 us), but it is in series with TensorE several times per layer (means, root, scales, rows, mixing), and what stands in its queue ahead of such a link makes TensorE wait and then work at the lower clock. e11 gives 8.6 us for these tiles, which I had put at nothing, about half as idle time and half as slower work. Of my two named terms, turn_rows ahead of the means is refuted (e6), and the wait on R was too small: some 1.9 us for my 0.3, most of which goes away with the tiles in e11.

**Phases 2 to 5, -2.** Right in sign and inside 0 to -4: -3.7 on the mean of the cores, -3.2 against cores 4 to 7. (The 5.7 us of waits that I started from hold 3.5 us on ScalarE; I had read one row of 1.5.) The late edits' worth on the kernel before, 1.2 to 1.6%, I had underrated.

**Sum.** -9.5 was forecast for the slowest core's span, and +8.1 came on the mean of the cores (+11.6 against cores 4 to 7). 12.0 us of the difference are at add 14 (+2.0 for my -10), 7.4 in phase 1, and the late phases give back 1.7.

**The rivals.** Lag didn't come: VectorE's waits on masks are 0.6 us in phase 1. Smooth didn't either. *Two engines in each other's way*, chance 0.08, was the mechanism at work, but sized as a doubling of GpSimd's operations and a tenth on VectorE's: 434.5. In truth the held operation of VectorE waits for the whole of GpSimd's. The Trainium skill (SBUF — State Buffer, Who interferes with whom) says that a VectorE instruction with two SBUF inputs contends with a GpSimd instruction that reads SBUF, that the shared port pair is an exclusive lock, and that issue order decides who blocks. The trace agrees on the hold: 0.36 became 3.60 beside 0.92 and 2.79. On the order it can't decide: by the records VectorE's strip started 0.44 us ahead of GpSimd's addition (44.44 and 44.88), would by itself have ended 0.10 us before it, and was the one held, but spans on GpSimd are rough. The gather's issue that ran on GpSimd from 43.91 was not what held it: in e1 such an issue (42.62 to 43.57) ran beside the strip, which kept its 0.34. *Eaten*, 435.5, had the right sign of doubt, image 1's chain "in the middle of TensorE's work", but too small a size. No case that I wrote down had two costs of 8 us together, so the range ended at 441.

## What to carry to other kernels

When a change lets the bounding engine start earlier, list what ran inside its old wait: each item can come back as a wait, plus a cold clock, unless it gets a new cover. An engine that is 70% busy was no cover here for work placed ahead of a link between two engines; look at what is queued ahead of each such link, not at the sum. And an operation on GpSimd is not free because GpSimd has time: look which two-input operations of VectorE it meets, and try the parts of a change by themselves, since here one of them was worth 1.2 to 1.6% and the other cost 2.6%.

## What the runs showed of the hardware

- A VectorE operation with two SBUF inputs was held until GpSimd's work was done: 0.36 us became 3.60 beside a one-input operation of 0.92 and a two-input one of 2.79 that followed it, and 0.34 became 3.63 beside a two-input one of 3.05.
- Cutting the GpSimd operation doesn't always let VectorE in: beside one operation of 0.93 us and four pieces of 392 elements (3.22 us in all) the same operation took 4.03 us. Beside six pieces of 224 elements the strip took 0.58 and four row operations 2.89 instead of 1.54.
- Both engines can be stretched: while VectorE added two tiles in 3.80 us instead of 2.40 (e14), GpSimd's addition of 784 elements beside it took 2.40 instead of 1.85.
- GpSimd's price for a two-input addition: 1.85 us for 784 elements, 3.05 for 1344, but 2.79 for the 1568 of the row biases.
- After a wait of 6.4 us, and after waits of 3.7 and 1.1 us close together, TensorE did the next group of line matmuls at its lower level (1.2 GHz): 2.42 and 2.40 us instead of 1.33.
